# Another order of the pieces in the head of a two-layer graph convolution kernel

## The chip, the cores and the metric

The kernel runs on one core of a Trainium2 chip. Its engines each work through their own list of instructions: PE (matrix products and transposes), DVE and ACT (element-wise work and copies), POOL (indirect fetches and additions here) and SP (which issues DMA transfers). They meet through semaphores alone. The metric is the device time of one execution in microseconds (us), the median of several runs.

## The reference

A graph of N = 3125 nodes has 53,125 edges, sorted by destination. `sage_conv` averages the rows of all sources of a node and adds two matrix products:

```
def sage_conv(x, edge_index, Wl, bl, Wr):
    msg = x[src]
    agg = jax.ops.segment_sum(msg, dst, num_segments=N_NODES)
    cnt = jax.ops.segment_sum(jnp.ones((edge_index.shape[1],), x.dtype), dst, num_segments=N_NODES)
    agg = agg / jnp.maximum(cnt, 1.0)[:, None]
    return agg @ Wl.T + bl + x @ Wr.T
h = sage_conv(x, edge_index, W1l, b1l, W1r)
h = jax.nn.relu(h)
out = sage_conv(h, edge_index, W2l, b2l, W2r)
return _layernorm(x + out, axis=-1)
```

The first layer goes from 256 to 512 features, the second from 512 to 256. All data are float32.

## The kernel before

Instead of gathering rows, the kernel builds a matrix of edge counts (how many edges go from each source to each destination) and multiplies it by the features. The counts stand in on-chip memory in fp16 as six strips of 500 destinations and one of 125. The features, as parts of fp16, are split into a high part and a low part, both scaled by a power of two that follows from the largest value of x.

The work falls into a head, seven steps (one for each strip) and a tail. Step s multiplies strip s by the parts of x (lines of `sum_part`), puts the sums through both layers' weights, and builds strip s + 1 on the side. The tail multiplies all strips by the second layer's rows and normalises. The head, with which this document deals, has to build strip 0, to turn the weights and the first four strips of x, and to find the scale and the parts.

The head's order is written out by hand. `first_plan` returns a list of pieces, and PE and ACT both walk through it (`first`); each takes those pieces that concern it. The pieces are:

- C: counts by which the first edge of each group of five destinations (a pane) is looked for; C 0 for strip 0, C 1 for the others
- T k: four transposes of a 128 x 128 block of the weights (L1187), copied by ACT (L1035); T 0 and 1 need w1r, T 2 and 3 need w1l, T 4 to 7 the second layer's weights
- X (s, k): four transposes of x for strip s (L1198), copied by ACT (L1043)
- U (s, m): an early sum, x of strip s times the first layer's right-hand weights, two products that the trace shows as four matmuls 128 x 500 in f32, copied by ACT (L1047)
- R g: the turn of the fetched edges of strip g (L1217, L1218); G: the sum of degrees
- W k: a window of 20 destinations of strip 0: four matmuls 128 x 125 in fp16, copied by ACT (L1057). Both operands are made by DVE, two windows at a time (`hot_batch`, L758), and two batches may stand at once: batch i waits for the windows of batch i - 2
- M, P: the largest value of x is turned (L1249), and the scale is spread over all partitions
- D, O: two small sums from which follows whether any pane has too many edges (the flag)
- J: the branch on the flag; behind it stand a slow and a fast way, and the data here take the fast one
- S c: the high part of a fifth of x, made by ACT (L1050)

DVE's list is written out apart (L848 and on), with the same semaphores: `find_rows`, `find_edges`, `max_piece` (the largest value of one of four pieces of x, L696), `join_rows`, `take_slots`, `take_degree`, `find_scale`, `take_scale`, the hot batches, and behind the branch `finish_first`, with `low_part` (L765), which waits for the high part of the same fifth. PE's M waits for `xmax_ready` and for the degrees:

```
pe.wait_ge(xmax_ready if which == 0 else zmax_ready, 1)
if which == 0:
    pe.wait_ge(degree_read, 1)
```

SP issues the loads in a fixed order: the edges' destinations, two pieces of x, then, once the edges of strip 0 have been fetched, the last two pieces of x, w1l and the second layer's weights. w1r is loaded from ACT's queue at the start. POOL fetches edges by index: first the rows near the pane starts of strip 0, then its edges, then the rows for the other strips, then the edges of strip 1.

Of the kernel before, what the change touches and what calls it, by code (L numbers as in the profile page):

```python
# [5 lines left out]
def bass_sage_resnorm(nc: bass.Bass, x: bass.AP, src: bass.AP, dst: bass.AP, w1l: bass.AP, b1l: bass.AP,  # L6
# [15 lines left out]
    P = 128  # L22
    N, D = x.shape
# [4 lines left out]
    T = N // ST  # L28
# [4 lines left out]
    NG = NFULL + 1  # L33
# [43 lines left out]
    with ctx:  # L77
# [246 lines left out]
        def windows_in(b):  # L324

            return WLAST if b == NFULL else WPS if b < NFULL else 0

        def batches_in(b):

            return -(-windows_in(b) // BATCH)  # L330
# [27 lines left out]

        def first_plan():

            plan = [("C", 0), ("C", 1), ("T", 0), ("T", 1), ("X", (0, 0)), ("X", (0, 1)), ("U", (0, 0)), ("U", (0, 1)),
                    ("R", 0), ("U", (0, 2)), ("U", (0, 3)), ("W", 0), ("W", 1), ("G", 0)]
            made = 2
            rest = []
            for s in range(1, HOIST):
                rest += [("X", (s, 0)), ("X", (s, 1))] + [("U", (s, m)) for m in range(HT)]
                if s == 1:
                    rest += [("T", 2), ("T", 3)]
            rest += [("T", k) for k in range(4, WBANKS)]
            after = {5: [("M", 0)], 7: [("P", 0)], 9: [("D", 0), ("S", 0)], 10: [("O", 0)], 12: [("J", 0), ("S", 1)],  # L370
                     14: [("S", 2)], 16: [("S", 3)], 18: [("S", 4)], len(rest) - 1: [("R", 1)]}
            for i, piece in enumerate(rest):
                plan.append(piece)
                plan += after.get(i, [])
                until = 2 + (WPS - 2) * i // (len(rest) - 1)
                plan += [("W", k) for k in range(made, until)]
                made = until
            return plan + [("W", k) for k in range(made, WPS)]
# [271 lines left out]
        def _(dve):  # L650
# [3 lines left out]
            def then(ins):  # L654

                ins.then_inc(prep, 1)
                steps[0] += 1
                dve.wait_ge(prep, steps[0])
# [16 lines left out]
            def take_scale(which):  # L675

                dve.wait_ge(scale_spread, which + 1)
                V.tensor_copy(scale[:, which:which + 1], bank[DEG][:, AT_SCALE:AT_SCALE + 1]).then_inc(scale_ready, 1)
                dve.wait_ge(scale_ready, which + 1)
                V.reciprocal(scale[:, 2 + which:3 + which], scale[:, which:which + 1]).then_inc(unscale_ready, 1)  # L680
# [11 lines left out]
            def max_piece(i):  # L692

                a, b = XPIECES[i]
                dve.wait_ge(x_in_at[i], 32)
                return V.tensor_reduce(piece_max[0:T, i:i + 1], x_in[0:T, a:b, :].rearrange("p t f -> p (t f)"),  # L696
                                       AX.X, ALU.max, apply_absolute_value=True)
# [65 lines left out]
            def low_part(value, t0, n, which):  # L763

                return V.scalar_tensor_tensor(  # L765
                    out=parts[0:T, t0:t0 + n, D:2 * D], in0=value, scalar=scale[0:T, which:which + 1],
                    in1=parts[0:T, t0:t0 + n, 0:D], op0=ALU.mult, op1=ALU.subtract).then_inc(low_ready, 1)
# [88 lines left out]
            def find_rows(a, b, counted):  # L856
                dve.wait_ge(rows_counted, counted)
                then(V.tensor_scalar(base_row[0:GS, a:b], bank[DEG][0:GS, a:b], float(ROW), float(-ROW),
                                     ALU.mult, ALU.add))
                then(V.tensor_scalar(base_edge[0:GS, a:b], base_row[0:GS, a:b], 0.0, float(E - ROW), ALU.max, ALU.min))  # L860
                V.tensor_copy(near_index[0:GS, a:b], base_edge[0:GS, a:b]).then_inc(near_ready, 1)
# [7 lines left out]
            then(V.tensor_tensor(disorder, dst_i, dst_next, ALU.is_gt))  # L869
            then(V.tensor_reduce(odd, disorder, AX.X, ALU.add))  # L870
            find_edges(0, 1, near_in[0], 1)
            find_rows(1, NG, 2)
            max_piece(0)
            max_piece(1)
            dve.wait_ge(tables_ready, 3)
            join_rows(0)
            take_slots(0)
# [9 lines left out]
            find_scale(0)  # L887
            hot_batch(0, 6)
            take_scale(0)
            dve.wait_ge(ends_summed, 1)  # L890
            then(V.tensor_tensor(pane_edges[0:GS, :], bank[DEG][0:GS, AT_END:AT_END + NG], first_edge[0:GS, 0:NG],
                                 ALU.subtract))
            then(V.tensor_scalar(pane_over[0:GS, :], pane_edges[0:GS, :], float(CAP), None, ALU.is_gt))
            then(V.tensor_reduce(pane_most[0:GS, :], pane_over[0:GS, :], AX.X, ALU.max))
            V.tensor_tensor(odd[0:GS, :], odd[0:GS, :], pane_most[0:GS, :], ALU.add).then_inc(odd_ready, 1)
            hot_batch(0, 7)
            dve.wait_ge(odd_summed, 1)
            V.tensor_copy(flag, bank[DEG][0:1, AT_ODD:AT_ODD + 1]).then_inc(flag_ready, 1)

            def finish_first():  # L900
                hot_batch(0, 8)
                join_rows(1)
                for i in range(9, batches_in(0)):
                    hot_batch(0, i)
                for c in range(NSPLIT):
                    dve.wait_ge(high_ready, c + 1)
                    low_part(x_in[0:T, c * XC:(c + 1) * XC, :], c * XC, XC, 0)
                    if c == 1:
                        take_slots(1)

            dve.wait_ge(flag_ready, 1)
            slow = dve.value_load(flag[0:1, 0:1])
# [571 lines left out]
```

## Time and profile before

| what | value |
|---|---|
| median of 3 runs | 549.82 us (548.61 to 549.87) |
| profiled execution | 547.29 us, with a span of 545.4 us |
| PE busy | 512.0 us (94%) |
| DVE, ACT, POOL busy | 236.1, 170.6 and 48.4 us |
| chain that ended last | PE 88%, DVE 5%, ACT 2%, DMA 2% |
| granted PE clock, mean | 0.986 |

The profiled execution is 2.5 us shorter than the median; durations below are its own. The chain is followed back from the last instruction: PE's share of it says how much of the span had nothing but PE's own work in front of the end. In the page's 40 slices, of 13.6 us each, PE shows 9 (90% or more) from the eighth slice to the last but one; in six of the first seven it is less busy. In the timeline's rows the bracket at the end is the idle time of the engine before that row, with what ended it; a row of several instructions (x4) merges those that followed one another.

### The profile page before, as it was taken

What the parts mean: (1) busy time and instruction counts of PE and PEld (TensorE: products, weight loads), DVE (VectorE), ACT (ScalarE), POOL (GpSimd) and SP (SyncE); (2) the same over time, 40 slices, a digit from 0 to 9 for tenths busy, and PEclk for the clock granted to TensorE, in tenths of its full rate; (3) what the DMA queues carried; (4) which work ended last, traced back from release to release, by engine and by line L of the source; (5) the groups of instructions that cost most, each with busy time, mean ns of one, the idle gap of its engine ahead of it and who ended that gap; (6) DMA issues with size and microseconds to landing.
All of it is one profiled execution on the core that took longest, in us unless ns stands there. A gap on an engine that the chain in (4) does not pass through costs nothing.

```text
span 545.4 us, 6743 instructions
## 1 busy us (share of the span) xinstructions
PE 512.0 (94%) x2630; PEld 291.8 (53%) x2630; DVE 236.1 (43%) x541; ACT 170.6 (31%) x319; POOL 48.4 (9%) x40
## 2 busy tenths in 40 slices
PE   2967688999999999999999999999999999999995
PEld 2634354545554554455455544544965666666663
DVE  4663268654465565364544424100143163323232
ACT  1345472342334334322533342311223031111111
POOL 5601102000210220040001000010000000000000
PEclk9997799999999999999999999999999999999999
DMA  6670218002731300130021001200538722111211
GB/s 156 115 180 8 51 58 340 0 11 67 280 136 38 103 1 0 29 93 1 9 67 38 0 11 45 60 11 9 142 80 302 306 81 80 47 52 44 56 42 34
DMA packets 23710, 43.44 MB, mean 80 GB/s; under 512 B 3280, under 2 KB 20810, under 8 KB 22907
## 3 DMA queue, kind: packets, MB, share of 16 engines
q1 hardware_dynamic: 21723, 41.53, 25.2%
q0 software_dynamic: 896, 0.90, 0.7%
q10 hardware_dynamic: 1056, 0.53, 0.3%
q8 instruction: 23, 0.38, 0.3%
q14 instruction: 12, 0.10, 0.1%
HBM read 24.85 MB, written 18.10 MB: 79 GB/s over the span
## 4 chain that ended last, share of the span: by engine, by line
PE 88%; DVE 5%; ACT 2%; DMA 2%; issue 1%; SPq 0%; ACTq 0%; DVEq 0%
PE bank L1163 87%; DVE parts L765 2%; DVE work L758 1%; ACT parts L1050 1%; DMA work<-z_rows 1%; DMA counts<-in_dst 1%; DVE counts L853 1%; PE bank L1187 0%; DVE piece_max L696 0%; PE bank L1198 0%; ACT counts L1057 0%; ACT counts L1043 0%; PE bank L1323 0%; ACT work L1154 0%; ACT counts L1047 0%
## 5 line engine op out<-in xcount | busy, mean ns | idle before, releaser
L1163 PE MATMUL bank<-counts 128*128 128x500 f32 (+4 forms) x450 | 192.3, 561 | 3.8 <-ACT counts L1043 3.6
L758 DVE TENSOR_TENSOR work<-work 128x1024 f16<-128x1024 f16 (+4 forms) x164 | 105.0, 686 | 106.6 <-PE bank L1163 106.5
L1163 PE MATMUL bank<-counts,parts 125*128 125x500 f16 (+1 forms) x700 | 145.7, 351 | 1.4 <-ACT counts L1057 1.4
L1163 PE MATMUL bank<-parts,counts 125*125 125x512 f16 x625 | 135.5, 379 | 1.0 <-DVE parts L765 1.0
L1057 ACT CAST counts<-bank 128x500 f16<-128x500 f32 (+1 forms) x157 | 90.0, 577 | 116.8 <-PE bank L1163 116.8
L1163 PEld LDWEIGHTS bank<-parts,counts 125*125 125x125 f16 x625 | 85.1, 136 | 51.1 <-DVE parts L765 1.9
L1163 PEld LDWEIGHTS bank<-counts 128*128 128x128 f32 (+2 forms) x450 | 77.4, 192 | 57.6 <-issue 50.0
L1163 PEld LDWEIGHTS bank<-counts,parts 125*128 125x128 f16 x700 | 61.5, 97 | 55.2 <-issue 2.9
L1163 PEld LDWEIGHTS bank<-work 128*128 128x128 f16 x625 | 49.0, 100 | 59.8 <-issue 41.7
L1163 PE MATMUL bank<-work 128*128 128x125 f16 x625 | 62.5, 223 | 4.3 <-DVE work L758 2.1
L988 DVE SCALAR_TENSOR_TENSOR work<-bank,udegree,work 125x256 f32<-125x256 f32 x25 | 12.1, 483 | 77.0 <-PE bank L1163 59.7
L1154 ACT ACTIVATE work<-work,deviation 125x256 f32<-125x256 f32 x25 | 15.0, 600 | 87.8 <-DVE deviation L1007 87.8
L799 DVE TENSOR_REDUCE zmax<-bank 125x1 f32<-125x256 f32 x25 | 10.6, 425 | 64.8 <-ACT counts L1101 64.8
L606 POOL DMA_INDIRECT work<-in_dst,chunk_index x7 | 11.3, 1611 | 175.6 <-DVE work L707 156.9
L624 POOL TENSOR_TENSOR xs<-xs,b_row 125x1024 f32<-125x1024 f32 x6 | 15.3, 2553 | 125.0 <-PE bank L1323 107.0
L1101 ACT COPY counts<-bank 125x256 f32<-125x256 f32 x25 | 9.3, 372 | 33.8 <-PE bank L1163 33.8
L1093 ACT ACTIVATE counts<-counts,b1T 128x500 f32<-128x500 f32 x16 | 11.4, 712 | 17.4 <-DVE counts L790 17.4
L780 DVE SCALAR_TENSOR_TENSOR counts<-bank,scale,inverse 128x500 f32<-128x500 f32 (+1 forms) x14 | 9.4, 679 | 16.0 <-PE bank L1163 16.0
L790 DVE TENSOR_TENSOR counts<-bank,counts 128x500 f32<-128x500 f32 x16 | 10.9, 679 | 11.0 <-PE bank L1163 10.3
L1047 ACT COPY counts<-bank 128x500 f32<-128x500 f32 x16 | 9.2, 577 | 18.7 <-PE bank L1163 18.7
L1163 PE MATMUL bank<-ones,counts 128*100 128x1 f16 x49 | 4.5, 225 | 10.2 <-DVE counts L853 10.2
L1093 ACT ACTIVATE counts<-bank,b1T 128x500 f32<-128x500 f32 (+1 forms) x12 | 6.9, 573 | 20.9 <-PE bank L1163 20.9
(105 smaller groups left out, 219.4 us busy)
## 6 DMA issues: line engine op xcount, KB each, us to landing
counts_strips<-counts SPq DMA_DIRECT2D x2, 3125.0 KB, 13.8
counts<-counts_strips SPq DMA_DIRECT2D x1, 6250.0 KB, 19.6
z_rows<-counts SPq DMA_DIRECT2D x25, 120.0 KB
work<-z_rows SPq DMA_DIRECT2D x5, 600.0 KB
work<-residual_rows SPq DMA_DIRECT2D x25, 120.0 KB
out_dram<-work SPq DMA_DIRECT2D x25, 120.0 KB
xs<-in_x SPq DMA_DIRECT2D x6, 480.0 KB
residual_rows<-xs SPq DMA_DIRECT2D x5, 480.0 KB
```

The costliest lines, as they stand in the source:

```text
L606: G.indirect_dma_start(to, None, ap.rearrange("(e o) -> e o", o=1), bass.IndirectOffsetOnAxis(index, 0)).then_inc(landed, 16)
L624: G.tensor_tensor(here, here, b2, ALU.add).then_inc(b2_added, 1)
L758: return V.tensor_tensor(hot[:, at % 2, 0:pairs, :, 0:r], each, mine, ALU.is_equal)
L765: return V.scalar_tensor_tensor(out=parts[0:T, t0:t0 + n, D:2 * D], in0=value, scalar=scale[0:T, which:which + 1], in1=parts[0:T, t0:t0 + ...
L780: V.scalar_tensor_tensor(out=aggT[:, k, 0:cols], in0=bank[AGG[k]][:, 0:cols], scalar=scale[:, 2:3], in1=inverse[:, 0:cols], op0=ALU.mult, ...
L790: V.tensor_tensor(hT[:, m, :], bank[HID[m % 2]][:, 0:SB], early_x[s][:, m, :], ALU.add)\
L799: largest = V.tensor_reduce(zmax[0:T, s * TPS + n:s * TPS + n + 1], b[0:T, 0:D], AX.X, ALU.max, apply_absolute_value=True)
L988: V.scalar_tensor_tensor(out=row, in0=b[0:T, 0:D], scalar=per_node, in1=row, op0=ALU.mult, op1=ALU.add).then_inc(high_joined, 1)
L1057: A.copy(to, bank[BUILT[at % 2]][:, 0:n * KEYS].rearrange("p (u t d) -> p t u d", t=ST, d=PANE))\
L1093: A.activation(hT[:, m, 0:cols], hT[:, m, 0:cols] if early else bank[HID[m % 2]][:, 0:cols], ACT.Relu, bias=b1T[:, m:m + 1]).then_inc(h_re ...
L1154: A.activation(y[0:T, n, :], y[0:T, n, :], ACT.Identity, scale=deviation[0:T, n, 1:2], bias=deviation[0:T, n, 2:3]).then_inc(normed, 1)
L1163: return M.matmul(o, a, b, start=start, stop=stop)
```

## The change

The list of `first_plan` and DVE's list are put in another order; no instruction is added or taken away, and no semaphore is changed. The lists of SP and POOL are the same as before. The first counts stay in front, and the first transposes of weights and x and the first early sum move ahead of C 1. M moves from behind the early sums of strip 1 to behind X (2, 0); P, D, O and the branch move back along with it, and two high parts instead of one stand ahead of the branch.

```diff
-            plan = [("C", 0), ("C", 1), ("T", 0), ("T", 1), ("X", (0, 0)), ("X", (0, 1)), ("U", (0, 0)), ("U", (0, 1)),
+            plan = [("C", 0), ("T", 0), ("T", 1), ("X", (0, 0)), ("X", (0, 1)), ("U", (0, 0)), ("C", 1), ("U", (0, 1)),
...
-            after = {5: [("M", 0)], 7: [("P", 0)], 9: [("D", 0), ("S", 0)], 10: [("O", 0)], 12: [("J", 0), ("S", 1)],
...
+            after = {8: [("M", 0)], 10: [("P", 0)], 11: [("S", 0)], 12: [("D", 0)], 13: [("O", 0), ("S", 1)],
...
             find_edges(0, 1, near_in[0], 1)
-            find_rows(1, NG, 2)
             max_piece(0)
             max_piece(1)
+            find_rows(1, NG, 2)
...
             take_scale(0)
+            hot_batch(0, 7)
             dve.wait_ge(ends_summed, 1)
...
-            hot_batch(0, 7)
+            hot_batch(0, 8)
             dve.wait_ge(odd_summed, 1)
...
             def finish_first():
-                hot_batch(0, 8)
                 join_rows(1)
-                for i in range(9, batches_in(0)):
-                    hot_batch(0, i)
                 for c in range(NSPLIT):
+                    if 9 + c < batches_in(0):
+                        hot_batch(0, 9 + c)
+                    if c == 4:
+                        take_slots(1)
                     dve.wait_ge(high_ready, c + 1)
                     low_part(x_in[0:T, c * XC:(c + 1) * XC, :], c * XC, XC, 0)
-                    if c == 1:
-                        take_slots(1)
```

On PE, at the start of the program (bank2 takes the counts, bank0 and bank1 the transposes, bank3 and bank4 the early sums, bank5 the turned rows), before:

```order
L1163 MATMUL bank2<-ones16,counts 100x1 x49
L1187 MATMUL bank0<-ident,counts 128x128 x4
L1187 MATMUL bank1<-ident,counts 128x128 x4
L1198 MATMUL bank0<-ident,counts 128x125 x4
L1198 MATMUL bank1<-ident,counts 128x125 x4
L1163 MATMUL bank3<-counts 128x500 x2
L1163 MATMUL bank4<-counts 128x500 x2
L1217 MATMUL bank5<-ident,work 128x100
```

and now:

```order
L1163 MATMUL bank2<-ones16,counts 100x1 x7
L1187 MATMUL bank0<-ident,counts 128x128 x4
L1187 MATMUL bank1<-ident,counts 128x128 x4
L1198 MATMUL bank0<-ident,counts 128x125 x4
L1198 MATMUL bank1<-ident,counts 128x125 x4
L1163 MATMUL bank3<-counts 128x500 x2
L1163 MATMUL bank2<-ones16,counts 100x1 x42
L1163 MATMUL bank4<-counts 128x500 x2
L1217 MATMUL bank5<-ident,work 128x100
```

The 42 counts of C 1 moved from the front of the transposes to between U (0, 0) and U (0, 1). Further on in PE's list, around the maxima (L1249; bank6 and bank7 take the windows, 128x500 are early sums), before:

```order
L1163 MATMUL bank4<-counts 128x500 x2
L1249 MATMUL bank2<-ident,amax 1x128
L1163 MATMUL bank6<-work 128x125 x4
L1187 MATMUL bank0<-ident,counts 128x128 x4
L1163 MATMUL bank7<-work 128x125 x4
L1187 MATMUL bank1<-ident,counts 128x128 x4
L1163 MATMUL bank2<-srow,ones 128x1
L1163 MATMUL bank6<-work 128x125 x4
L1198 MATMUL bank0<-ident,counts 128x125 x4
L1163 MATMUL bank7<-work 128x125 x4
L1198 MATMUL bank1<-ident,counts 128x125 x4
L1163 MATMUL bank2<-counts,ident 100x7
```

and now:

```order
L1163 MATMUL bank6<-work 128x125 x4
L1187 MATMUL bank0<-ident,counts 128x128 x4
L1163 MATMUL bank7<-work 128x125 x4
L1187 MATMUL bank1<-ident,counts 128x128 x4
L1163 MATMUL bank6<-work 128x125 x4
L1198 MATMUL bank0<-ident,counts 128x125 x4
L1249 MATMUL bank2<-ident,amax 1x128
L1163 MATMUL bank7<-work 128x125 x4
L1198 MATMUL bank1<-ident,counts 128x125 x4
L1163 MATMUL bank6<-work 128x125 x4
L1163 MATMUL bank3<-counts 128x500 x2
L1163 MATMUL bank2<-srow,ones 128x1
```

W 6, T 2, W 7, T 3, W 8 and X (2, 0) now stand ahead of M, and the scale's product (srow) behind U (2, 0). On ACT, around its branch (L1050 is a high part, L1043 a copy of X, L1047 of U, L1057 of a window), before:

```order
L1057 CAST counts<-bank6 128x25x20
L1047 COPY counts<-bank3 128x500
L1120 TENSOR_LOAD flag
L1121 COMPARE_AND_BRANCH
L1050 ACTIVATE parts<-counts,scale 125x5x256
L1057 CAST counts<-bank7 128x25x20
L1047 COPY counts<-bank4 128x500
```

and now:

```order
L1047 COPY counts<-bank4 128x500
L1050 ACTIVATE parts<-counts,scale 125x5x256
L1057 CAST counts<-bank6 128x25x20
L1043 COPY counts<-bank0 128x500
L1057 CAST counts<-bank7 128x25x20
L1043 COPY counts<-bank1 128x500
L1120 TENSOR_LOAD flag
L1121 COMPARE_AND_BRANCH
L1050 ACTIVATE parts<-counts,scale 125x5x256
```

The branch moved behind U (2, 3), the second high part and both copies of x for strip 3.

## Rows read from the trace of the kernel before

**Rows 1.** windows, busy time (and count) of each engine, PEclk, DMA share, GB/s

```profile
100.00:200.00 100.00, 99.73 (x532) 51.56 (x531) 55.51 (x102) 36.71 (x68) 12.62 (x6) 1.00 0.26 87
```

**Rows 2.** timeline of PE in the head: start, duration, operation, idle time before

```profile
10.96 3.77 PE L1163 MATMUL bank<-ones,counts 128*100 128x1 f16 x42 [2.71 <-DVE counts L853]
14.59 1.95 PE L1187 MATMUL bank<-ident,counts 128*128 128x128 f32 x8
...
18.86 3.62 PE L1163 MATMUL bank<-counts 128*128 128x500 f32 x8 [0.67 <-ACT counts L1043]
22.32 0.25 PE L1217 MATMUL bank<-ident,work 100*128 100x100 f32 x1
...
32.60 1.89 PE L1163 MATMUL bank<-counts 128*128 128x500 f32 x4
...
34.56 1.89 PE L1163 MATMUL bank<-counts 128*128 128x500 f32 x4
40.10 0.27 PE L1249 MATMUL bank<-ident,amax 128*1 128x128 f32 x1 [3.64 <-DVE degree L736]
...
46.30 0.47 PE L1163 MATMUL bank<-counts,ident 100*100 100x7 f32 x2 [1.10 <-DVE scale L678]
...
47.54 3.64 PE L1163 MATMUL bank<-counts 128*128 128x500 f32 x4
...
57.75 0.39 PE L1163 MATMUL bank<-work 128*128 128x125 f16 x4 [2.06 <-issue]
...
65.20 3.27 PE L1163 MATMUL bank<-counts 128*128 128x500 f32 x4 [2.12 <-ACT counts L1043]
...
79.96 3.55 PE L1163 MATMUL bank<-counts,parts 125*128 125x500 f16 x16 [1.35 <-ACT counts L1057]
...
86.52 0.41 PE L1163 MATMUL bank<-work 128*128 128x125 f16 x4 [2.12 <-DVE work L758]
```

**Rows 3.** windows, the three stretches at the lower clock

```profile
45.20:52.00 6.80, 5.70 (x19) 3.19 (x20) 1.90 (x9) 3.59 (x6) 0.00 (x0) 0.50 0.00 0
...
58.90:62.20 3.30, 3.30 (x15) 2.07 (x14) 1.05 (x3) 2.51 (x4) 1.05 (x2) 0.50 0.01 2
...
65.70:69.00 3.30, 3.30 (x9) 1.55 (x8) 0.07 (x1) 0.49 (x2) 0.00 (x0) 0.50 0.02 5
```

**Rows 4.** timeline of DVE in the head

```profile
18.91 0.29 DVE L707 SCALAR_TENSOR_TENSOR work<-work 100x128 f32<-100x128 f32 x1
...
34.76 1.28 DVE L758 TENSOR_TENSOR work<-work 128x1024 f16<-128x1024 f16 x2 [0.45 <-PE bank L1163]
35.96 2.28 DVE L696 TENSOR_REDUCE piece_max<-counts 125x1 f32<-125x2048 f32 x1
...
39.80 0.15 DVE L736 TENSOR_SCALAR degree<-bank 125x4 f32<-125x4 f32 x1
...
80.80 4.47 DVE L765 SCALAR_TENSOR_TENSOR parts<-counts,scale,parts 125x1280 f16<-125x1280 f32 x3
```

**Rows 5.** timeline of SP's issues, and DMA issues (last number: us to landing)

```profile
21.28 0.88 SPq L477 DMA_DIRECT2D counts<-in_L_gnn_W1l  x1
22.20 2.54 SPq L478 DMA_DIRECT2D counts<-in_L_gnn_W2l  x1
...
counts<-in_L_gnn_W1l SPq DMA_DIRECT2D x1, 512.0 KB, 14.1
counts<-in_L_gnn_W2l SPq DMA_DIRECT2D x1, 512.0 KB, 14.9
```

**Rows 6.** timeline of ACT in the head

```profile
73.25 1.36 ACT L1050 ACTIVATE parts<-counts,scale 125x1280 f16<-125x1280 f32 x1
74.52 0.56 ACT L1057 CAST counts<-bank 128x500 f16<-128x500 f32 x1
...
75.44 0.60 ACT L1057 CAST counts<-bank 128x500 f16<-128x500 f32 x1
```

**Rows 7.** the chain that ended last, at ACT's branch: start, duration, what

```profile
56.32 3.37 issue
```

More of the change, by code:

```diff
@@ L369, in first_plan @@
             rest += [("T", k) for k in range(4, WBANKS)]
-            after = {5: [("M", 0)], 7: [("P", 0)], 9: [("D", 0), ("S", 0)], 10: [("O", 0)], 12: [("J", 0), ("S", 1)],
-                     14: [("S", 2)], 16: [("S", 3)], 18: [("S", 4)], len(rest) - 1: [("R", 1)]}
+            after = {8: [("M", 0)], 10: [("P", 0)], 11: [("S", 0)], 12: [("D", 0)], 13: [("O", 0), ("S", 1)],
+                     15: [("J", 0), ("S", 2)], 17: [("S", 3)], 19: [("S", 4)], len(rest) - 1: [("R", 1)]}
             for i, piece in enumerate(rest):
```

## The prediction

> **What bounds the kernel now.** I read the page first: PE is busy for 94% of the span and the chain that ended last is 88% PE. The windows come next: between 100 and 200 us PE is busy for 99.73 of 100 us [rows 1], so behind the head only PE's own work counts, and a head that ends earlier moves all that follows by as much. The head is the stretch up to the first matmul of step 0, at 79.96 [rows 2]. PE's timeline there shows where it stood: 3.64 us before the maxima (L1249, 40.10) for the DVE's degree, 2.06 us at the branch (57.75), 2.12 us for ACT (65.20), 1.35 us before step 0, and, inside step 0, 2.12 us at 86.52 for the first hot batch of strip 1. Last the clock: full between, but 0.50, the lower of its two levels (1.2 GHz), from 45.2 to 52, from 58.9 to 62.2 and from 65.7 to 69 [rows 3]. An early sum (U) with its window (W) takes 1.96 us at full clock (32.60 to 34.56), U alone some 1.73; the U at 47.54 took 3.64 for its four matmuls.
>
> **The change part by part.** I follow the new order from what it can't move to the start of step 0. All times are those of the profiled execution: 547.29 us with a span of 545.4.
>
> *The start.* T0, T1, X(0,0), X(0,1) and U(0,0) now stand in front of the 42 counts of C1, so PE no longer waits for the comparisons behind which C1 stood. From 14.59 to U(0,0) it took 4.27 us with its wait for ACT; the two U took 3.46, and C1 3.7 (10.9 to 14.6). Laid end to end from 8.3, when C0 ends, that is 8.3 + 4.27 + 3.46 + 3.7 = 19.7. The turn of rows R0 (22.32 before) also needs the joined rows, which DVE ends at 19.2 [rows 4]; DVE's find_rows, now behind two maxima, is in front of that join and ends with C1 at about 18.5. So R0 comes at 19.7, 2.6 us earlier; 1.5 to 3.1 are the bounds (PE slower or faster while x lands). The later find_rows costs nothing: it feeds six fetches on POOL, and what they bring is read behind the last maximum, at 38.3 in the kernel before (two steps ahead of L736 at 39.80); without that cover it would cost the 3 to 4 us by which they shift.
>
> *What doesn't move.* Neither SP's nor POOL's list is reordered. The last piece of x is queued on SP just ahead of w1l, and w1l landed at 21.28 + 14.1 = 35.4, w2l at 22.20 + 14.9 = 37.1 [rows 5]. So that piece lands between 33.7 (one such spacing ahead of w1l) and 35.4; I take 34.2. Its maximum began at 35.96 in the kernel before, behind hot batch 4 (34.76), which waited for W5. With R0 2.6 us earlier that batch ends at 33.4, and the maximum starts at 34.2 with the data. From its start to the end of take_degree's first step are 3.99 us (35.96 to 39.95) [rows 4]: M0 runs at 38.3, not 40.10.
>
> *From M0 to U(2,3).* While PE waited there, six pieces stood behind M0. Now W6, T2, W7, T3, W8 and X(2,0) stand ahead of it and run from 33.8 on, T2 not before w1l at 35.4. Behind M0 come W9 and X(2,1), then hot batch 5 (1.2 us on DVE, to 39.5) lets W10 go, and U(2,0) starts at 39.9, not 47.54. The scale's row is ready while U(2,0) runs, so the waits for P0 and D0 have work in front. Four U with three W are 4 x 1.96 - 0.23 = 7.6; P0 and D0 some 0.7, an estimate (the first product of D0 took 0.47 at the lower clock, 46.30): U(2,3) ends at 48.2.
>
> *ACT and the branch.* ACT copies U(2,3) (to 48.8), makes high part S1 (1.27 us, 73.25 to 74.52) and four copies of 0.46 (74.52 to 75.44 is two) [rows 6]: 51.9. Then comes its branch, which stood for 3.37 us before the next ACT instruction [rows 7]: ACT goes on at 55.3. Left are S2 to S4 and 17 copies, 3.8 + 7.9 = 11.7: the last window is stored at 67.0, and step 0 starts at 67.1. The flag itself costs nothing: O0 follows U(2,3), and W14, X(3,0), W15 and X(3,1) run meanwhile. PE's branch showed 2.06 us, but with U(2,2) still queued in front of it; now short work stands there, so it may show up to 2.06 + 1.73 = 3.8 (49.9 to 53.7). U(3,0) and U(3,1) then end at 57.4, and ACT wants the second one at 55.3 + 1.27 + 3 x 0.46 = 58.0: 0.6 us of cover.
>
> The row says 3.37 us for a branch. The Trainium skill's "Advanced Engine Details and Errata" (Control Flow Timing) gives some 108 ns for a compare-and-branch; by that figure step 0 would start 3.3 us earlier, an estimate from that page. "Runtime: NRT & Kernel Launch" (Instruction fetch mechanics) says that a taken branch out of the pages at hand has to fetch its target by DMA first; the trace agrees with this one, and the sum keeps 3.37.
>
> *Low parts.* Five low parts of 1.49 us (4.47 for three, 80.80) stood behind all hot batches; now four of them stand between and behind the last ones, and the fifth behind take_slots. Behind the turn of rows R1, DVE has six small steps (some 1.5, an estimate by the 0.29 of L707, which is of their size), one low part (1.5) and the first hot batch of strip 1 (1.2): 4.2 us. Step 0 starts some 1.5 after R1 (W24 and a wait like the 1.35 of before), and PE asks for its first window 4.4 behind that start (86.52 - 2.12 - 79.96): 1.7 us to spare, so the wait of 2.12 goes.
>
> *Sum at full clock.* 79.96 - 67.1 = 12.9, and 2.1: 15.0.
>
> *Clock.* Gaps of 2.06 and 2.12 on PE were each followed by a stretch at the lower clock, and so, five us later, was the one of 3.64. After the change I expect one behind the branch, which now shows the longest gap: a stretch like that at 58.9 (3.3 us) costs U(3,0) and U(3,1) 1.7, one like the first (6.8 us) 3.4, less 0.6 of cover; I take 1.5. The waits for w1l (1.6) and for M0 (1.0) together are shorter than that 3.64; a stretch there costs 1.7 to 3.4 in the four U(2), all on the path; I take 1.0, about even odds. Nothing and 6.2 are the ends.
>
> So 15.0 - 2.5 = 12.5: 534.8 against 547.29. The runs of the kernel before stand higher, with a median of 549.82; the same difference from there gives 537.3.
>
> **The rivals.**
> *DVE late.* The low parts wait in order for high parts from ACT, and hot batches now queue behind them. If ACT's S2 and S3 come after the window before them, batches 11 and 12 are late by up to a low part each, and with the batch of strip 1 three: 3 x 1.5 = 4.5. For it: ACT is the late engine behind the branch. Against it: S2 comes first there, before PE needs batch 10. Time: 537.3 + 4.5 = 541.8.
> *No change.* The head ends earlier but hands it back: the spill of strip 0 must land before step 0's sums are taken. Its start moves along with step 0, so I find no place where a fixed time takes over; also, x could land so late that all shifts by it, but 35.4 at the latest costs 1.2. Time: 549.8, the median of before.
> *Slower: the clock stays down.* If the gaps between 33.8 and 38.3 bring the lower level and it stays until step 0, the work behind M0 counts double: eight U (13.8), 16 W (3.7), seven transposes of four (3.4, from half of the 1.95 that two took at 14.59) and small ones (0.9) are 21.8, at half 43.6; with the branch (3.8) step 0 starts at 38.3 + 43.6 + 3.8 = 85.7, 5.7 later than before, less 2.1: 549.82 + 3.6 = 553.4. It decides beyond 15.0 + 1.6 of loss, that is over 33 us at the lower level; before there were 13.4 in the whole head, and the full clock came back each time.
>
> **How the numbers follow.** The forecast has 0.70, with its own range from 532.3 (no loss to the clock, and against a run like the profiled one: 547.29 - 15.0) to 542.2 (6.2 lost to the clock and x at 35.4: 15.0 - 7.4 = 7.6 left of 549.82). DVE late has 0.20, no change 0.06, slower 0.04. The range for 8 in 10 holds the first two, from 532.3 to 543. A measurement of this kernel can tell 0.3% (1.6 us) from no change: faster 0.90, same 0.06, slower 0.04.
>
> **What would show it.** M0 (L1249) near 38.3; U(2,0) near 40; ACT's first high part behind the branch near 55.5 and its gap still about 3.4; the first matmul of step 0 at 67 to 71; no wait of PE for DVE before the first window of strip 1; a lower clock behind the branch alone, or behind the wait for w1l too. M0 still at 40, hot batches that PE waits for at L758, or a clock of 0.50 over most of 38 to 67 would make it wrong.

## The result and the profile after

The changed kernel takes 534.8 us (median of 4 runs, 533.89 to 535.26) against 549.64 us (4 runs, 548.61 to 549.87): a ratio of 0.9731 with a 95% interval of 0.9713 to 0.9749. In a later comparison (e12) it was 537.23 against 549.38 us, 0.9769 (0.9743 to 0.9794). The two medians of this one kernel lie 2.4 us apart, and their intervals barely meet, so a difference of that size between other runs tells little. The profiled execution took 535.26 us with a span of 533.4, which is 12.0 us less than the one of before; the forecast was 12.5 less, and 537.3.

PE's timeline of the changed kernel, at the places that answer to [rows 2]:

```profile
12.90 3.70 PE L1163 MATMUL bank<-counts 128*128 128x500 f32 x4 [0.67 <-ACT counts L1043]
...
20.20 0.25 PE L1217 MATMUL bank<-ident,work 100*128 100x100 f32 x1
...
35.62 0.66 PE L1187 MATMUL bank<-ident,counts 128*128 128x128 f32 x4 [1.07 <-DMA counts<-in_L_gnn_W1l]
...
38.25 0.27 PE L1249 MATMUL bank<-ident,amax 128*1 128x128 f32 x1 [0.58 <-DVE degree L736]
...
39.92 1.94 PE L1163 MATMUL bank<-counts 128*128 128x500 f32 x4
...
48.57 0.19 PE L1163 MATMUL bank<-ones,odd 128*1 128x1 f32 x2
...
53.91 0.43 PE L1163 MATMUL bank<-work 128*128 128x125 f16 x4 [3.71 <-issue]
54.14 3.59 PE L1163 MATMUL bank<-counts 128*128 128x500 f32 x4
...
66.11 0.40 PE L1163 MATMUL bank<-work 128*128 128x125 f16 x4 [1.14 <-ACT counts L1057]
...
69.88 3.55 PE L1163 MATMUL bank<-counts,parts 125*128 125x500 f16 x16 [1.35 <-ACT counts L1057]
...
74.15 0.40 PE L1163 MATMUL bank<-work 128*128 128x125 f16 x4
```

The turn R0 runs at 20.20, not 22.32. M0 (L1249) runs at 38.25 and waits only 0.58, the first U(2) at 39.92, 7.6 us earlier than before. Behind R0 the waits of over 1 us that are left are T2's for w1l (1.07), the branch (3.71), 1.14 for a copy and the 1.35 ahead of step 0, which starts at 69.88 instead of 79.96. The first window of strip 1 (74.15) follows without a wait. DVE's rows, which answer to [rows 4], show why: the last maximum now waits for x, and the two first hot batches of strip 1 are under way at 71.34.

```profile
34.11 2.29 DVE L696 TENSOR_REDUCE piece_max<-counts 125x1 f32<-125x2048 f32 x1 [0.20 <-DMA counts<-in_x]
...
71.34 2.47 DVE L758 TENSOR_TENSOR work<-work 128x1024 f16<-128x1024 f16 x4
```

The windows of the same kernel (columns as in [rows 1]) show one stretch at the lower clock, behind the branch, where [rows 3] had three; from 100 to 200 PE is busy throughout.

```profile
12.90:16.40 3.50, 3.50 (x5) 1.38 (x6) 2.91 (x6) 0.00 (x0) 1.53 (x2) 1.00 0.02 5
...
40.00:48.50 8.50, 8.50 (x34) 4.17 (x34) 4.74 (x14) 4.97 (x8) 1.00 (x1) 1.00 0.04 12
54.20:57.50 3.30, 3.30 (x6) 1.20 (x5) 0.00 (x0) 1.82 (x2) 0.17 (x1) 0.50 0.10 26
...
100.00:200.00 100.00, 100.00 (x530) 51.57 (x529) 52.96 (x101) 37.36 (x70) 12.00 (x6) 1.00 0.26 87
```

The first of these rows misleads. Its clock reads 1.00, but U(0,0) took 3.50 us in it, while U(0,1), the same work, took 1.77 from 18.43 on. The clock record in this trace begins only at 16.6, and the column takes what lies ahead of the record as full. So the first rise of the clock is read below from durations and from where the record begins, and the mean granted clocks leave that stretch out.

ACT's timeline around its branch, which answers to [rows 6, 7]:

```profile
51.80 0.61 ACT L1043 COPY counts<-bank 128x500 f32<-128x500 f32 x1
55.40 1.36 ACT L1050 ACTIVATE parts<-counts,scale 125x1280 f16<-125x1280 f32 x1 [2.99 <-issue]
...
57.77 0.58 ACT L1047 COPY counts<-bank 128x500 f32<-128x500 f32 x1 [0.55 <-PE bank L1163]
...
59.73 0.58 ACT L1047 COPY counts<-bank 128x500 f32<-128x500 f32 x1 [0.91 <-PE bank L1163]
...
63.66 0.58 ACT L1047 COPY counts<-bank 128x500 f32<-128x500 f32 x1 [0.67 <-PE bank L1163]
```

ACT's branch shows 2.99 us behind the last copy (3.39 before in the same view, 3.37 in [rows 7]), and then ACT waits three times for PE: 0.55, 0.91 and 0.67. The chain that ended last tells which engine sets the time there:

```profile
53.91 9.72 PE bank L1163 x32
...
63.66 0.58 ACT counts L1047
64.24 1.26 ACT parts L1050
```

From the branch to 63.63 it runs over PE's early sums and windows, and only from the copy of the last U on over ACT, with S4 (64.24) and nine copies behind it. ACT's branch is not on it.

The 12.0 us can be told apart with the two profiles. M0 comes 1.85 earlier (40.10 to 38.25). From M0 to step 0 it took 39.86 and now takes 31.63, so 8.23 less. In this stretch PE's waits went from 8.3 (1.65 + 1.10 + 2.06 + 2.12 + 1.35) to 6.5 (0.34 + 3.71 + 1.14 + 1.35): 1.7. PE's six pieces that moved ahead of M0 are 2.0 (three W at 0.24, three groups of transposes at 0.44). What remains, 4.5, is the clock: PE was busy at the lower level for 12.3 us in [rows 3] and for 3.3 now, and half of the difference is 4.5. From the start of step 0 to the end it took 465.5 and now 463.5: the wait of 2.12 in step 0 is gone, and the gain is a little less than that.

### The profile page after: what moved, and what is told of

It is laid out like the page before. It is cut to its first block, busy times and chain, and to the rows that moved or that the text cites. A ratio compares the mean times of both kernels' runs of the same rounds, so it can differ in the third digit from the quotient of the medians.

```text
span 533.4 us, 6743 instructions
## 1 busy us (share of the span) xinstructions
PE 508.3 (95%) x2630; PEld 288.5 (54%) x2630; DVE 234.0 (44%) x541; ACT 170.4 (32%) x319; POOL 49.3 (9%) x40
## 4 chain that ended last, share of the span: by engine, by line
PE 85%; DMA 7%; DVE 4%; ACT 2%; issue 1%; SPq 0%; POOL 0%; DVEq 0%
PE bank L1163 85%; DMA counts<-in_x 3%; DMA work<-z_rows 2%; ACT parts L1050 1%; DVE parts L765 1%; DMA counts<-in_dst,counts 1%; DMA counts<-in_dst 1%; DVE work L758 1%; DMA work<-in_src,chunk_index 0%; ACT counts L1057 0%; DVE piece_max L696 0%; ACT counts L1035 0%; PE bank L1323 0%; SPq L459 0%; ACT work L1154 0%
## 5 line engine op out<-in xcount | busy, mean ns | idle before, releaser
L1163 PE MATMUL bank<-counts 128*128 128x500 f32 (+3 forms) x450 | 191.4, 558 | 1.7 <-ACT counts L1043 1.5
L758 DVE TENSOR_TENSOR work<-work 128x1024 f16<-128x1024 f16 (+4 forms) x164 | 102.7, 672 | 92.8 <-PE bank L1163 92.6
L1057 ACT CAST counts<-bank 128x500 f16<-128x500 f32 (+1 forms) x157 | 89.8, 576 | 109.5 <-PE bank L1163 109.3
L1163 PEld LDWEIGHTS bank<-counts 128*128 128x128 f32 (+1 forms) x450 | 76.6, 191 | 55.3 <-issue 49.7
L1047 ACT COPY counts<-bank 128x500 f32<-128x500 f32 x16 | 9.2, 577 | 19.4 <-PE bank L1163 19.4
L765 DVE SCALAR_TENSOR_TENSOR parts<-work,scale,parts 125x1280 f16<-125x1280 f32 (+2 forms) x6 | 8.0, 1327 | 11.4 <-ACT parts L1050 11.4
```

The source lines that it names most:

```text
L758: return V.tensor_tensor(hot[:, at % 2, 0:pairs, :, 0:r], each, mine, ALU.is_equal)
L765: return V.scalar_tensor_tensor(out=parts[0:T, t0:t0 + n, D:2 * D], in0=value, scalar=scale[0:T, which:which + 1], in1=parts[0:T, t0:t0 + ...
L1057: A.copy(to, bank[BUILT[at % 2]][:, 0:n * KEYS].rearrange("p (u t d) -> p t u d", t=ST, d=PANE))\
L1163: return M.matmul(o, a, b, start=start, stop=stop)
```

## The experiments

Times vary by some us from execution to execution even of one kernel (the kernel before: 546.8 to 553.3 in 23 runs), so the verdicts rest on places in the profiles first. This table has them for all kernels; R0 is L1217, the last maximum the last L696 of the head, M0 L1249, and "rest" goes from step 0's start to the end of the span.

| kernel | R0 | last maximum | M0 | step 0 | M0 to step 0 | rest | ratio to before (95%) |
|---|---|---|---|---|---|---|---|
| before | 22.32 | 35.96 | 40.10 | 79.96 | 39.9 | 465.5 | 1 |
| changed | 20.20 | 34.11 | 38.25 | 69.88 | 31.6 | 463.5 | 0.9731 (0.9713 to 0.9749) |
| e12, changed again | 23.26 | 37.56 | 41.70 | 72.16 | 30.5 | 464.7 | 0.9769 (0.9743 to 0.9794) |
| e1, old start | 24.41 | 38.04 | 42.18 | 73.80 | 31.6 | 463.5 | 0.983 (0.9784 to 0.9875) |
| e2, only the start | 19.81 | 34.65 | 38.79 | 78.44 | 39.6 | 465.1 | 0.9986 (0.9954 to 1.0018) |
| e3, old finish | 23.79 | 37.96 | 42.10 | 72.00 | 29.9 | 465.2 | 0.978 (0.9742 to 0.9818) |
| e4, only the finish | 24.18 | 37.82 | 41.96 | 80.95 | 39.0 | 462.8 | 0.9933 (0.991 to 0.9956) |
| e5, x late | 19.94 | 36.99 | 41.14 | 73.30 | 32.2 | 464.3 | 0.9832 (0.9801 to 0.9863) |
| e6, branch later | 23.47 | 37.75 | 41.89 | 73.28 | 31.4 | 463.3 | 0.9783 (0.9754 to 0.9813) |
| e7, S4 last | 19.63 | 35.01 | 39.16 | 67.64 | 28.5 | 464.1 | 0.9757 (0.9722 to 0.9792) |
| e8, both | 19.37 | 34.73 | 39.38 | 72.37 | 33.0 | 463.3 | 0.9735 (0.9705 to 0.9764) |
| e9, transposes ahead | 20.34 | 34.52 | 38.66 | 72.63 | 34.0 | 464.1 | 0.9758 (0.9725 to 0.9791) |
| e10, e9 and S4 last | 20.73 | 34.89 | 39.03 | 71.86 | 32.8 | 463.8 | 0.9735 (0.9709 to 0.9762) |
| e11, e9 with the old start | 24.35 | 37.98 | 42.12 | 73.20 | 31.1 | 463.8 | 0.982 (0.9786 to 0.9854) |

The last maximum and M0 move together: from one to the other it is 4.1 to 4.2 us in all but one (4.65 in e8, which had a lower clock there). So M0 does hang on that chain. Step 0 follows less closely, since a stretch at the lower clock lies behind M0 in some profiles and not in others. The kernels with the old order of the middle (before, e2, e4) need 39.0 to 39.9 from M0 to step 0, those with the new one 28.5 to 34.0. This is the largest part of the gain, and no run tests it alone: none puts the old order back between M0 and the branch with the rest changed, or moves only one of the two. The start alone (e2) and the finish alone (e4) gave 0.9 and 3.7 us, so most of the 12 to 15 falls to the middle by subtraction, and its split above rests on two profiles.

**e1, the changed kernel with the start of before.**

```diff
-            plan = [("C", 0), ("T", 0), ("T", 1), ("X", (0, 0)), ("X", (0, 1)), ("U", (0, 0)), ("C", 1), ("U", (0, 1)),
+            plan = [("C", 0), ("C", 1), ("T", 0), ("T", 1), ("X", (0, 0)), ("X", (0, 1)), ("U", (0, 0)), ("U", (0, 1)),
...
+            find_rows(1, NG, 2)
             max_piece(0)
             max_piece(1)
-            find_rows(1, NG, 2)
```

> The changed kernel with the start of before: C1 ahead of the transposes, find_rows ahead of the two maxima; the rest as changed. Theory (the head's end hangs on a chain from the last maximum over M0 and the four U(2) to ACT's list): the turn R0 comes 2.1 us later, hot batch 4 is late again, the last maximum starts at 36 instead of 34.1, M0 (L1249) runs at 40.1 instead of 38.25, and step 0 starts 1.9 us later: 536.7 us. Rival (the start buys nothing, since PE waits for w1l at 35.4 anyhow): M0 at 38.3 or absorbed behind it, 534.8.

539.13 us: 0.983 against 0.9731, slower by more than was expected; against the 0.9769 of e12 it is 0.6%, and the intervals overlap a little. PE's timeline:

```profile
19.11 5.46 PE L1163 MATMUL bank<-counts 128*128 128x500 f32 x8 [0.67 <-ACT counts L1043]
24.41 0.25 PE L1217 MATMUL bank<-ident,work 100*128 100x100 f32 x1
...
42.18 0.27 PE L1249 MATMUL bank<-ident,amax 128*1 128x128 f32 x1 [1.30 <-DVE degree L736]
```

R0 is 4.2 us later than in the changed kernel, and M0 and step 0 are each 3.9 later (each of the two profiles has one stretch of 3.4 us at the lower clock between M0 and step 0, this one from 43.3): what is lost at the start arrives at step 0, and by the profile the rival is out. But R0 is later than in the kernel before too, with the same order: here the first two U (19.11) took 5.30, there 3.46. The clock record begins at 22.9 here and at 17.9 there. How much of the 4.2 is the order's can't be told from this run: with a late rise R0 came at 23.3 to 23.8 in the new order too (e3, e6, e12).

**e2, the kernel before with the new start alone** (the edit of e1 the other way round).

> The kernel before with the new start alone. Theory: M0 at 38.25 instead of 40.10, and all behind it 1.9 us earlier: 547.8 us. Rival (the waits behind M0 swallow it): 549.6. A third: it also spares a stretch at the lower clock, 546 or less; the granted clock tells.

548.56 us, 0.9986 (0.9954 to 1.0018): this does not tell the theory from the first rival. In the profile R0 is at 19.81, M0 at 38.79 and step 0 at 78.44, 1.3 and 1.5 earlier than before:

```profile
19.81 0.31 PE L1217 MATMUL bank<-ident,work 100*128 100x100 f32 x1 [1.36 <-DVE work L707]
...
38.79 0.27 PE L1249 MATMUL bank<-ident,amax 128*1 128x128 f32 x1 [4.80 <-DVE degree L736]
```

With the old order PE then stands 4.80 before M0 and not 3.64, since it comes to M0 early; the chain over DVE sets the time. The third theory is out: behind that wait the clock was at its lower level from 39.2 to 52.8, longer than in the kernel before (45.2 to 52.0).

**e3, the changed kernel with DVE's old order behind the branch.**

```diff
                 join_rows(1)
+                for i in range(9, batches_in(0)):
+                    hot_batch(0, i)
                 for c in range(NSPLIT):
-                    if 9 + c < batches_in(0):
-                        hot_batch(0, 9 + c)
-                    if c == 4:
-                        take_slots(1)
                     dve.wait_ge(high_ready, c + 1)
                     low_part(x_in[0:T, c * XC:(c + 1) * XC, :], c * XC, XC, 0)
+                    if c == 1:
+                        take_slots(1)
```

> The changed kernel with the DVE order of before behind the branch: all hot batches, then the low parts with take_slots behind the second. Theory: three low parts (4.6 us) and the six steps stand between R1 and the first hot batch of strip 1, which is ready at 75.6 where PE asks at 74.15: a wait of about 1.5 us at L758 in step 0 comes back, 536.3 us. Rival 1 (DVE has time, the order does nothing): 534.8. Rival 2 (low parts between hot batches delay windows): a little under 534.8.

537.06 us. DVE's and PE's timelines in step 0:

```profile
72.00 4.47 DVE L765 SCALAR_TENSOR_TENSOR parts<-counts,scale,parts 125x1280 f16<-125x1280 f32 x3
76.39 2.47 DVE L758 TENSOR_TENSOR work<-work 128x1024 f16<-128x1024 f16 x4
```

```profile
72.00 3.55 PE L1163 MATMUL bank<-counts,parts 125*128 125x500 f16 x16 [1.35 <-ACT counts L1057]
...
77.73 0.41 PE L1163 MATMUL bank<-work 128*128 128x125 f16 x4 [1.29 <-DVE work L758]
```

Three low parts stand behind take_slots, the hot batch starts at 76.39, and PE waits 1.29 for it, where 1.5 was expected; no profile with the new finish shows such a wait. The rest takes 465.2, against 463.5 in the first profile and 464.7 in e12, so it does not size the loss, and the time, 0.978, can't be told from e12's 0.9769. The low parts do not delay windows in the new order either: in both profiles of the changed kernel PE waits nowhere for DVE between the branch and step 0. So the theory holds by the wait, and both rivals are out.

**e4, the kernel before with DVE's new order behind the branch** (the edit of e3 the other way round, with hot batch 8 in front).

> The kernel before with the new DVE order behind the branch alone. Theory: the wait of 2.12 us for DVE at the first window of strip 1 goes and nothing else moves: 547.5 us. Rival (a high part comes late and hot batches wait behind its low part): 549.6 or more, with PE waits at L758 in the head.

545.33 us, 0.9933 (0.991 to 0.9956): 3.7 us faster, 2.4 to 4.9, more than the 2.1 expected. The rest is 462.8 instead of 465.5, and PE waits nowhere at L758, neither in the head nor at the first window of strip 1 (compare 86.52 in [rows 2]), so the rival is out:

```profile
85.22 0.40 PE L1163 MATMUL bank<-work 128*128 128x125 f16 x4
```

Why it is more than 2.1 stays open: the mean granted clock of its runs was 0.982 to 0.985, with a median of 0.985, that of the 23 runs of the kernel before beside it 0.979 to 0.989, with 0.981. Of 545 us that is some 2 (an estimate, for a PE that is always busy), but no run tells whether it comes from the edit.

**e5, w1l loaded ahead of the last piece of x.**

```diff
             for i, (a, b) in enumerate(XPIECES):
                 if i == XFIRST:
                     sp.wait_ge(gathered, 32)
+                if i == len(XPIECES) - 1:
+                    sp.dma_start(w1_in[:, 0], w1l.rearrange("(m p) f -> p m f", p=P)).then_inc(w_in[1], 16)
                 sprayed(x_in[:, a:b, :], node_rows(x, a * T, b - a), x_in_at[i])
-            sp.dma_start(w1_in[:, 0], w1l.rearrange("(m p) f -> p m f", p=P)).then_inc(w_in[1], 16)
```

> The changed kernel with w1l loaded ahead of the last piece of x instead of behind it. Theory (the landing of x is the anchor): the piece lands 1.2 to 1.7 us later, the last maximum starts at 35.4 to 35.8, M0 at 39.5 to 39.9, step 0 as much later: 536.0 to 536.5 us; PE's wait for w1l (1.07) goes without any gain. Rival (PE's own order with w1l is what counts): 533.7 to 534.8.

539.41 us. DVE's and PE's timelines (lines are one higher here):

```profile
32.38 1.28 DVE L759 TENSOR_TENSOR work<-work 128x1024 f16<-128x1024 f16 x2 [0.45 <-PE bank L1164]
36.99 2.29 DVE L697 TENSOR_REDUCE piece_max<-counts 125x1 f32<-125x2048 f32 x1 [3.33 <-DMA counts<-in_x]
```

```profile
41.14 0.37 PE L1250 MATMUL bank<-ident,amax 128*1 128x128 f32 x1 [4.72 <-DVE degree L737]
```

DVE waited 3.33 us for x and PE 4.72 for the maximum; the maximum is 2.9 later than in the changed kernel, M0 2.9, step 0 3.4. The anchor is right. The piece was delayed by 2.9 and not by 1.2 to 1.7: its two issues on SP took 4.45 us behind w1l (19.83 to 24.28), ahead of it 1.9 in the changed kernel (19.37 to 21.28); why is open. From 40.0, within that wait, to 46.8 the clock was at its lower level; the first U(2) took 3.55 (from 43.43).

**e6, the branch behind U(3,0).**

```diff
-                     15: [("J", 0), ("S", 2)], 17: [("S", 3)], 19: [("S", 4)], len(rest) - 1: [("R", 1)]}
+                     15: [("S", 2)], 16: [("J", 0)], 17: [("S", 3)], 19: [("S", 4)], len(rest) - 1: [("R", 1)]}
```

> The changed kernel with the branch behind U(3,0), so that PE's branch has 1.73 us of work queued in front of it. Theory (a branch takes 3.4 to 3.8 us from where an engine's sequencer reaches it, and work queued ahead covers it): PE shows about 2.1 us of idle time instead of 3.71, W17 runs at 56.3 instead of 57.57, and step 0 starts 1.2 us earlier: 533.6 us. Rival (the branch costs PE the same 3.7 us wherever it stands, or ACT's branch, now 2.3 us later, sets the end): 534.8 or more.

537.41 us, not faster. PE's and ACT's timelines:

```profile
56.12 1.94 PE L1163 MATMUL bank<-counts 128*128 128x500 f32 x4 [0.94 <-ACT counts L1043]
60.85 0.40 PE L1163 MATMUL bank<-work 128*128 128x125 f16 x4 [2.79 <-issue]
```

```profile
58.10 0.58 ACT L1047 COPY counts<-bank 128x500 f32<-128x500 f32 x1 [0.31 <-PE bank L1163]
61.29 0.57 ACT L1057 CAST counts<-bank 128x500 f16<-128x500 f32 x1 [2.61 <-PE bank L1163]
```

PE shows 2.79 us at the branch, less than 3.71 and more than the 2.1 expected. But ACT now had its copies done before, and waited 2.61 for PE's first window behind the branch. From M0 to step 0 it took 31.4, with no stretch at the lower clock; the order of the changed kernel took 30.5 in e12, without one as well. The theory of cover holds in part; the gain that it promised did not come.

**e7, S4 behind the last window.**

```diff
-                     15: [("J", 0), ("S", 2)], 17: [("S", 3)], 19: [("S", 4)], len(rest) - 1: [("R", 1)]}
+                     15: [("J", 0), ("S", 2)], 17: [("S", 3)], len(rest) - 1: [("R", 1)]}
...
-            return plan + [("W", k) for k in range(made, WPS)]
+            return plan + [("W", k) for k in range(made, WPS)] + [("S", 4)]
```

> The changed kernel with the last high part S4 behind the last window on ACT; its low part is read only by the last five of step 0's 25 blocks. Theory (ACT's list sets the end of the head from 63.7 on): the last window is stored 1.2 us earlier and step 0 starts at 68.6: 533.6 us. Rival (DVE's low part behind S4 then makes the first hot batch of strip 1 late): 534.8 to 536, with a wait at L758 in step 0.

535.08 us. ACT's timeline at the end of the head:

```profile
66.90 0.69 ACT L1057 CAST counts<-bank 128x500 f16<-128x500 f32 x1
67.37 1.46 ACT L1050 ACTIVATE parts<-counts,scale 125x1280 f16<-125x1280 f32 x1
```

From M0 to step 0 it took 28.5 us, without a lower clock, against 29.9 (e3) and 30.5 (e12): 1.4 to 2.0 less, and PE waited nowhere for DVE's first batch of strip 1. The pair e10 and e9 (32.8 and 34.0) shows 1.2 less again. So ACT's list does set the end of the head, by two pairs of profiles. The span, 531.8, is the shortest of all profiles, but the timed ratio, 0.9757, cannot be told from the changed kernel's.

**e8, both** (the edits of e6 and e7).

> Both of the last two: the branch behind U(3,0) and S4 behind the last window. Theory: the gains add, 532.4 us, since one lies before 63.7 on PE and the other behind it on ACT. Rival (one late engine behind both): no better than the better of the two.

534.72 us, 0.9735 (0.9705 to 0.9764), not told apart from e7 or from the changed kernel. In the profile M0 to step 0 took 33.0, with a stretch at the lower clock behind the branch, which showed 3.96 us there; another, from 35.9 to 39.3, followed a wait of 2.18 for w1l. Adding is not shown.

**e9, e10, e11: transposes ahead of the first counts.** The late R0 in e1, e3, e4 and e6 raised the question when PE first gets its full clock. e9 is the changed kernel with

```diff
             pe.wait_ge(ident_ready, 1)
+            for _ in range(18):
+                M.transpose(bank[BUILT[1]][:, 0:P], ident, ident)
```

e10 has this and the edit of e7, e11 this and the edit of e1.

> The changed kernel with 18 transposes of the identity on PE ahead of C0, in the 4.5 us in which PE waits for the edges; their output is overwritten. Theory (when PE first gets its full clock differs from execution to execution, from 11.7 to 24.9 in the ten profiles so far, and this moves the turn R0, which came between 19.4 and 24.4 and carries all behind it): with PE at work from 2.8 on, the full clock comes by 12, R0 at 19.3 to 20.2, the last maximum with the landing of x, and the runs lie closer together; 533.5 us. Rival (the first rise doesn't hang on what PE does ahead of the counts): 534.8 and the same spread as without.

> The same with S4 behind the last window as well. Theory: from M0 to step 0 it takes 1.4 us less, as 28.5 against 29.9 in the profiles without a lower clock; 532.1 us, the fastest of all. Rival: as the one without S4's move, 533.5.

> The changed kernel with the start of before (C1 ahead of the transposes) and the same 18 transposes ahead. Theory (the new start pays by keeping PE's slow first stretch off the path): with the full clock early, C1 takes 2.2 us and not 3.7, R0 comes at 19.5 to 20.5 in this order too, and the time is within 1 us of that of the new start with the transposes. Rival (the order itself pays, whatever the clock): R0 at 22, 1.9 us more than there. A third: the gap of 2.7 us between C0 and C1, which the old start has, lets the clock fall back, and R0 comes at 22 to 24.

PE's timeline of e9:

```profile
2.73 4.10 PE L1360 MATMUL bank<-ident 128*128 128x128 f32 x18 [2.73 <-POOL ident L599]
...
7.87 1.07 PE L1187 MATMUL bank<-ident,counts 128*128 128x128 f32 x8
10.24 1.93 PE L1198 MATMUL bank<-ident,counts 125*128 125x125 f32 x8 [1.30 <-DMA counts<-in_x]
12.83 3.70 PE L1163 MATMUL bank<-counts 128*128 128x500 f32 x4 [0.67 <-ACT counts L1043]
...
20.34 0.25 PE L1217 MATMUL bank<-ident,work 100*128 100x100 f32 x1
```

The clock rose behind the transposes: its record begins at 6.8, at full, and T0 and T1 took 1.07 (7.87) where 1.95 is the slow price. But over the wait for x (1.30) it fell again, to 0.50 from 10.2 to 17.0: the first U took 3.50 (12.83 to 16.33). R0 came at 20.34, and the time is 535.89 us, 0.9758 (0.9725 to 0.9791), against 0.9769 of the unchanged kernel beside it; the runs lie no closer together (534.19 to 539.09). So R0 came within 0.2 us of where the theory had it, but the clock was not full by 12, the runs did not draw together, and 533.5 us did not come; the time is nearer to the rival's. e10: 535.11 us, 0.9735 (0.9709 to 0.9762), with R0 at 20.73 and 32.8 from M0 to step 0 against 34.0 in e9, both with a lower clock behind the branch; not told apart from e9 or from the changed kernel. e11's timeline:

```profile
7.40 0.46 PE L1163 MATMUL bank<-ones,counts 128*100 128x1 f16 x7 [0.84 <-DVE counts L853]
10.57 3.77 PE L1163 MATMUL bank<-ones,counts 128*100 128x1 f16 x42 [2.71 <-DVE counts L853]
...
18.65 5.87 PE L1163 MATMUL bank<-counts 128*128 128x500 f32 x8 [0.67 <-ACT counts L1043]
24.35 0.25 PE L1217 MATMUL bank<-ident,work 100*128 100x100 f32 x1
```

In the old order the wait of 2.71 behind C0 followed, C1 (3.77) and the transposes ran at the slow price, and R0 came at 24.35: the third of the expectations, a little beyond its 22 to 24. 539.21 us, 0.982 (0.9786 to 0.9854), is slower than e9 by 0.6%, as e1 is than e12; the intervals just touch.

**e12, the changed kernel again.**

> The changed kernel as it is, beside the other three on the same chip. All theories: 534.8 us, within 1; by the theory of the first rise its runs are spread over 3 us or more, as those of the kernel before (546.8 to 553.3).

537.23 us (535.5 to 538.74): 2.4 above what was expected, with the expected spread of over 3 us. PE's timeline, and the window of U(0,1):

```profile
12.67 3.70 PE L1163 MATMUL bank<-counts 128*128 128x500 f32 x4 [0.67 <-ACT counts L1043]
16.16 3.76 PE L1163 MATMUL bank<-ones,counts 128*100 128x1 f16 x42
19.79 3.68 PE L1163 MATMUL bank<-counts 128*128 128x500 f32 x4
23.26 0.37 PE L1217 MATMUL bank<-ident,work 100*128 100x100 f32 x1
...
41.70 0.27 PE L1249 MATMUL bank<-ident,amax 128*1 128x128 f32 x1 [1.30 <-DVE degree L736]
...
57.03 0.40 PE L1163 MATMUL bank<-work 128*128 128x125 f16 x4 [3.39 <-issue]
```

```profile
19.80:23.20 3.40, 3.40 (x6) 1.37 (x6) 1.00 (x5) 0.00 (x0) 2.06 (x2) 1.00 0.96 196
```

The same kernel as in the first profile, and nearly the same places up to 16.16. But C1 took 3.63 and U(0,1) 3.47, which there took 2.03 (16.40 to 18.43) and 1.77: the clock rose 8 us later. The window's 1.00 does not show it; the record begins at 24.6 here, at 16.6 there. R0 and M0 are 3.1 and 3.5 later, step 0 2.3; what was lost at the start was partly won back behind the branch, where no stretch at the lower clock followed.

## Why the prediction was right

- *What bounds the kernel.* Right: all that the head gained arrived at the end. At step 0 the two profiles differ by 10.1, at the end by 12.0, and the 2.0 between are the wait in step 0.
- *The start.* R0 was put at 19.7 with bounds of 1.5 to 3.1 us earlier than before. The first profile has 20.20, 2.1 earlier. The bounds were wrong: the same order gave 19.4 to 20.7 in seven profiles and 23.3 to 23.8 in three, the old one 22.3 to 24.4 in four. What failed is that durations were laid end to end from one execution, at the clock that it happened to have: in the first profile U(0,0) took 3.50 where some 1.73 was taken, and C1 2.03 where 3.7 was, so that 19.7 came close by two errors that cancel. Where the clock rose early (e2, e7, e8) R0 was no earlier than 19.4, since it waited 0.8 to 1.4 for the joined rows. The later find_rows cost nothing, as said.
- *The anchor.* x at 34.2, the last maximum with it, M0 at 38.3: 34.11 and 38.25, and e5 moved it. It only holds where R0 is early; with R0 at 23.3 and later the maximum stands behind hot batch 4 again (e1, e3, e6, e11, e12).
- *From M0 to U(2,3).* U(2,0) at 39.92 (39.9 forecast), the end of U(2,3) at 48.57 (48.2).
- *ACT and the branch.* On ACT 2.99 was measured in the first profile and 2.71 (e3) to 3.41 (e11) in the others with the branch at this place; 3.37 was taken. PE showed 3.71 in the first profile, where up to 3.8 was forecast; over the profiles with the branch at this place it was 2.9 (e7) to 5.0 (e10). Wrong was the path behind the branch: the forecast let ACT run its list from its branch to the end without a wait, 11.8 us; 14.5 came (55.40 to 69.88), of which 1.1 is put down to the lower clock, since in e12, without it, it was 13.4 (58.77 to 72.16). ACT waited for PE in both (2.1 and 1.1 in all): the 0.6 us of cover for U(3,1) were too few, the chain runs over PE until 63.63, and the last copy counts with its full duration (0.67). From there on ACT's list is on the path, as e7 shows.
- *Low parts.* 2.1 forecast; 2.0 in the first profile, and with the old finish (e3) a wait of 1.29 came back.
- *Clock.* One stretch behind the branch, as forecast, in the first profile, and none in e12. No stretch followed the waits for w1l and M0 in the changed kernel, for which 1.0 was taken; one did in e1 (1.30 at M0, as in e12), e5 (4.72) and e8 (2.18 for w1l, where e7 had 2.23 and none), so the wait alone does not decide. The 15.0 at full clock were 1.9 too many, mostly for the reasons under ACT, and the 2.5 for the clock, of which 1.1 came, 1.4 too many: so 12.5 came close to 12.0 by two errors that nearly cancel.
- *The median.* 537.3 stood against 534.8 first and 537.2 again. The profiled execution of the kernel before (547.29) was near the lower end of its runs, so the difference of the medians came out at 14.8, and at 12.2 in e12, against 12.0 between the profiles. That 534.8 is also the number which the forecast set against the profiled execution is chance.
- *The rivals.* "DVE late" is out, since PE waits nowhere for DVE behind the branch in the changed kernel, "no change" by the result. "The clock stays down" did not come. But the clock is a larger part than the forecast shows: its sum holds the 6.2 that the kernel before lost (half of 12.3), less 2.5, so 3.7 unsaid; 4.5 of the 12.0 came in these two executions.

## What to carry to other kernels

Find the transfer whose landing the head can't beat, and put in front of its reader all work that does not need it; then look where the path passes to the engine that copies (here ACT, behind the last early sum), since its list decides the end from there, down to which of its pieces could wait until later. A stretch that runs at the clock's lower level in one profile may run at the full one in the next: take bounds of such a stretch from both prices, and compare places in the trace, not only medians, where runs of one kernel lie 1% apart.

## What was not expected of the hardware

- When PE first came to its full clock differed by 8 us and more between executions of one order: in the first profile U(0,1) took 1.77 us, in e12 3.47, with PE busy in nearly the same way up to there. The granted clock does not show it (1.00 in both). It may be what spreads the runs, which is not shown, since only profiled runs can be read: among the 23 runs of the kernel before, the six with a mean granted clock of 0.986 lie at 546.8 to 547.1 (three) and at 549.5 to 549.7 (three).
- The clock rose behind transposes alone: in e9 18 of them, in 4.1 us, brought T0 and T1 from 1.95 to 1.07 us, and the lower level came within the wait of 1.30 for x behind them.
- Behind its branch PE stopped once more for 0.81 us in e1, 0.69 in e12, and 0.39 in e5 and e7, within a group of products and without a wait that the profile shows; in the first profile it did not.
